# The opening of a two-layer attention kernel: own x first, more warm-up matmuls, and u's last products ahead of the turned maxima

## The diff under test

In words: block 4's x is loaded ahead of the two weights that make `w_u`, and its projection (`project_qk(1)`) and ACT's copy of it stand ahead of the product and copy of `w_u`; the opening warm-up has four matmuls in place of two; the row tiles 20 to 31 of the opening each have one more matmul of the same size just before them, into the same bank, which the real one overwrites; all of block 7's `project_u` stands ahead of `turn_max(0)`, in place of two quarters behind it; the last two of the four splits of u are made wholly by DVE (`take_u`), where ACT made the high part; and block 0's weights and factor move from ahead of the main loop to its steps 6 and 8.

```diff
--- before.py
+++ after.py
@@ -64,6 +64,8 @@
 SECOND = NW - SUB // 2
 
 
+WARM_FROM, ROW_WARM = 20, 1
+
 TILES = []
 for step in range(NOWN * KT + SKEW):
     if step < NOWN * KT:
@@ -142,6 +144,8 @@
 
 
 
+plan("act", 6, "weights", 0)
+plan("dve", 8, "factor", 0)
 plan_maximum(NOWN, spread(by_query(NOWN), [SLOT[0, j] for j in range(SKEW - 7)], ROWS_AT))
 for p in range(NOWN):
     for unit in (p, NOWN + p):
@@ -385,9 +389,10 @@
 
             eng.dma_start(w_all_sb[:, :, :], w_all).then_inc(wqk_in, 16)
             load_x(ARRIVAL[0])
+            load_x(ARRIVAL[1])
             eng.dma_start(w_vn_sb[:, :, :], w_vn).then_inc(wu_in, 16)
             eng.dma_start(w_fgh_sb[:, :, :], w_fgh).then_inc(wu_in, 16)
-            for i in range(1, NBLK):
+            for i in range(2, NBLK):
                 load_x(ARRIVAL[i])
             for i in range(3):
                 load_xt(i)
@@ -514,6 +519,8 @@
                 keys, block_at = (ks1, unit - LAYER1) if layer1 else (ks, unit)
                 if layer1 and s == 0:
                     eng.wait_ge(fg_ok, fg_steps(max(stacked(c), stacked(block_at))))
+                for _ in range(ROW_WARM if WARM_FROM <= k < FIRST_ROWS else 0):
+                    eng.matmul(row_bank(k), qs[0:STACK, 0:P], keys[0:STACK, at(c)], start=True, stop=True)
                 eng.matmul(row_bank(k), qs[0:STACK, block_at * QB + s * P:block_at * QB + (s + 1) * P],
                            keys[0:STACK, at(c)], start=True, stop=True).then_inc(rows_psum, 1)
 
@@ -706,10 +713,11 @@
 
             eng.wait_ge(zeroed, 1)
             zeros = nm_cols[:, :, :, :].rearrange("p a s k -> p (a s k)")[:, 0:QB]
-            for _ in range(2):
+            for _ in range(4):
                 eng.matmul(mx[:, 0, :], zeros[:, 0:P], zeros, start=True, stop=True)
             eng.wait_ge(wqk_in, 16)
             project_qk(0)
+            project_qk(1)
 
             eng.wait_ge(wu_in, 16 * 2)
             for ct in range(CT):
@@ -718,7 +726,6 @@
                                     w_fgh_sb[:, k, D:3 * D], start=(ct == 0 and k == 0),
                                     stop=(ct == CT - 1 and k == CT - 1), skip_group_check=True)
             mm.then_inc(wu_psum, 1)
-            project_qk(1)
 
             k = 0
             for i in range(NBLK):
@@ -731,17 +738,14 @@
                 for s in range(SUB):
                     row_tile(k)
                     k += 1
-                for s in range(SUB if i < NBLK - 1 else SUB // 2):
+                for s in range(SUB):
                     project_u(i, s)
             eng.wait_ge(ident_ok, 2)
             eng.wait_ge(zeroed, ZEROED)
             eng.wait_ge(ks_ones, 1)
             turn_max(0)
-            project_u(NBLK - 1, 2)
             for t in range(AHEAD):
                 scores(t)
-                if t == 1:
-                    project_u(NBLK - 1, 3)
             eng.wait_ge(w_in, 16 * W_LOADS)
             for t in range(NT):
                 if t + AHEAD < NT:
@@ -884,9 +888,9 @@
                       "h_take": h_take, "take_sums1": take_sums1, "decay": decay_of, "take_first": take_first}
 
             stack_hi(0)
+            stack_hi(1)
             eng.wait_ge(wu_psum, 1)
             eng.activation(w_u[:, :, :], acc_own[:, 0, 0:CT * 2 * D], ACT.Copy).then_inc(wu_ok, 1)
-            stack_hi(1)
             k = 0
             for i in range(NBLK):
                 if i + 2 < NBLK:
@@ -896,13 +900,9 @@
                     k += 1
                 if i in (2, 4):
                     split_u(i // 2 - 1)
-            weights(0)
             put_max(0)
-            split_u(2)
             for t in range(AHEAD):
                 exps(t)
-                if t == 1:
-                    split_u(3)
                 if t >= AHEAD - SPLIT_AHEAD:
                     hi(t - AHEAD + SPLIT_AHEAD)
             for t in range(NT):
@@ -950,6 +950,18 @@
                                       acc_own[:, m % 2, half * C:(half + 1) * C].rearrange("p (t d) -> p t d", t=SUB),
                                       u_st[:, tiles, 0:2 * D].bitcast(F32), ALU.subtract).then_inc(u_ok, 1)
 
+            def take_u(m):
+                eng.wait_ge(u_psum, m + 1)
+                for half in range(2):
+                    n = ARRIVAL[2 * m + half]
+                    tiles = slice(n * SUB, (n + 1) * SUB)
+                    from_psum = acc_own[:, m % 2, half * C:(half + 1) * C].rearrange("p (t d) -> p t d", t=SUB)
+                    single_port_copy(u_st[:, tiles, 0:2 * D], from_psum.rearrange("p t (d a) -> p t d a", a=1))\
+                        .then_inc(u_hi, 1)
+                    eng.wait_ge(u_hi, 2 * m + half + 1)
+                    eng.tensor_tensor(u_st[:, tiles, 2 * D:4 * D], from_psum, u_st[:, tiles, 0:2 * D].bitcast(F32),
+                                      ALU.subtract).then_inc(u_ok, 1)
+
             def rowmax(k):
                 unit, s, c = ROWS[k]
                 eng.wait_ge(rows_psum, k + 1)
@@ -1097,14 +1109,12 @@
                 if i in (2, 4):
                     split_u(i // 2 - 1)
             maximum(0)
-            split_u(2)
+            take_u(2)
+            take_u(3)
             eng.wait_ge(w_in, 16 * W_LOADS)
             eng.tensor_scalar(gbo[:, :], b_o_sb[:, :], gam[:, 1:2], None, ALU.mult).then_inc(const_ok, 1)
             eng.wait_ge(const_ok, 2)
-            factor(0)
             for t in range(AHEAD):
-                if t == 1:
-                    split_u(3)
                 if t < SPLIT_AHEAD:
                     split(t)
             for t in range(NT):
```

## What the kernel has to compute

```python
def layer0(x, q_weight, k_weight, v_weight, gamma):        # x: (4, 256, 4096)
    q = einsum('dc,bcn->bdn', q_weight, x)                 # 32 rows
    k = einsum('dc,bcn->bdn', k_weight, x)
    v = einsum('oc,bcn->bon', v_weight, x)                 # 256 rows
    attn = softmax(einsum('bdi,bdj->bij', q, k), axis=-1)
    return gamma[0] * einsum('bcj,bij->bci', v, attn) + x

def layer1(x, wf, bf, wg, bg, wh, bh, wv, bv, gamma):
    f, g, h = (einsum('bcn,oc->bon', x, w) + b[:, None] for w, b in ((wf, bf), (wg, bg), (wh, bh)))
    attn = softmax(einsum('bcq,bck->bqk', f, g), axis=-1)
    x0 = einsum('bck,bqk->bcq', h, attn)
    return (einsum('bcn,oc->bon', x0, wv) + bv[:, None]) * gamma[0] + x

out = layer1(layer0(x, ...), ...)
```

## Baseline

| what | value |
| --- | --- |
| median of 3 runs | 633.63 us (633.43 to 636.36) |
| the profiled execution | 634.26 us; span 632.5 us on the slowest core, 629.0 to 632.5 over the eight |
| granted TensorE clock, mean of each core | 0.962 to 0.973 |
| busy on the slowest core | PE 595.6 us (94%), ACT 479.0 (76%), DVE 446.0 (71%), POOL 416.9 (66%) |
| chain that ended last, by engine | PE 74%, DVE 11%, ACT 10%, issue 3%, DMA 1% |

### Its profile

One profiled execution on the slowest core, in us unless ns is written; L12 is line 12 of the kernel. 1 busy time (PEld: TensorE's weight loads), 2 busy tenths in 40 slices (PEclk: granted clock), 3 DMA queues, 4 the chain that ended last, 5 costly groups with the idle time before them and its releaser, 6 DMA issues.

```text
span 632.5 us, 7853 instructions; the slowest of 8 cores (629.0 to 632.5 us)
## 1 busy us (share of the span) xinstructions
PE 595.6 (94%) x2546; PEld 401.6 (63%) x2546; DVE 446.0 (71%) x756; ACT 479.0 (76%) x1044; POOL 416.9 (66%) x343
## 2 busy tenths in 40 slices
PE   6999989999989999998999999999979999999896
PEld 3777667677767767775877777687746444444342
DVE  1895888887877778767788777478458747778332
ACT  1997889999889999879989978967658435445561
POOL 3266887985457868776778857675739357447593
PEclk9995999999999999999999999999999799999999
DMA  8910000000000000000000000000000000000001
GB/s 217 310 61 2 0 1 1 1 1 1 0 2 0 2 1 1 1 2 0 1 1 1 0 2 0 1 1 2 0 1 1 1 0 2 17 18 18 17 18 50
DMA packets 5032, 11.87 MB, mean 19 GB/s; under 512 B 800, under 2 KB 1152, under 8 KB 4480
## 3 DMA queue, kind: packets, MB, share of 16 engines
q1 hardware_dynamic: 4992, 11.37, 5.8%
HBM read 9.28 MB, written 2.10 MB: 18 GB/s over the span
## 4 chain that ended last, share of the span: by engine, by line
PE 74%; DVE 11%; ACT 10%; issue 3%; DMA 1%; SPq 0%; ACTq 0%
PE mx L517 12%; PE acc_own L565 8%; PE st L545 8%; PE acc_own L566 8%; PE acc_own L567 8%; PE acc L658 7%; DVE negmax L956 7%; PE acc L580 4%; PE acc L581 4%; ACT mx L798 3%; PE st L634 2%; PE acc_own L634 2%; PE aux L589 2%; ACT e_t L832 1%; DMA x_own<-in_x 1%
## 5 line engine op out<-in xcount | busy, mean ns | idle before, releaser
L455 POOL TENSOR_TENSOR p_lo<-e_t,p_hi 128x512 fp32r<-128x512 f32 x227 | 290.3, 1297 | 124.2 <-DVE p_hi L989 76.8
L956 DVE TENSOR_REDUCE negmax<-mx 128x1 f32<-128x512 f32 x368 | 247.5, 686 | 118.6 <-PE mx L517 117.0
L798 ACT ACTIVATE mx<-mx,negmax 128x512 f32<-128x512 f32 x240 | 160.3, 668 | 39.4 <-DVE negmax L956 36.5
L832 ACT ACTIVATE e_t<-st 128x512 f32<-128x512 f32 x256 | 153.9, 603 | 21.8 <-PE st L545 20.8
L517 PE MATMUL mx<-k_stack,q_stack 96*128 96x512 f32 x368 | 153.2, 434 | 13.8 <-ACT mx L798 9.8
L464 POOL TENSOR_TENSOR s<-e 128x512 f32<-128x512 f32 x64 | 81.8, 1313 | 51.9 <-PE acc L664 51.7
L989 DVE TENSOR_REDUCE p_hi<-e_t 128x512 fp32r<-128x512 f32 x159 | 107.3, 676 | 4.9 <-ACT e_t L832 4.9
L517 PEld LDWEIGHTS mx<-k_stack,q_stack 96*128 96x128 f32 x368 | 70.9, 193 | 61.1 <-ACT mx L798 27.0
L565 PE MATMUL acc_own<-p_hi,xt_hi 128*128 128x512 f32 x256 | 108.3, 423 | 1.0 <-DVE y L1012 1.0
L545 PE MATMUL st<-q_stack,k_stack 98*128 98x512 f32 x256 | 104.9, 411 | 3.3 <-ACT e_t L832 2.7
L566 PE MATMUL acc_own<-p_hi,xt_lo 128*128 128x512 f32 x256 | 102.1, 399 | 0.0
(11 more groups left out here) (128 smaller groups left out, 636.6 us busy)
## 6 DMA issues: line engine op xcount, KB each, us to landing
xt_raw<-in_xt SPq DMA_DIRECT2D x4, 1024.0 KB, 20.0
x_own<-in_x SPq DMA_DIRECT2D x4, 512.0 KB, 11.1
x_oth<-in_x SPq DMA_DIRECT2D x4, 512.0 KB, 11.8
out<-y SPq DMA_DIRECT2D x8, 256.0 KB, 2.5
w_vn_sb<-in_w_vn SPq DMA_DIRECT2D x1, 256.0 KB, 6.0
w_v_sb<-in_w_v SPq DMA_DIRECT2D x1, 256.0 KB, 16.9
w_all_sb<-in_w_all SPq DMA_DIRECT2D x1, 160.0 KB, 3.3
w_fgh_sb<-in_w_fgh SPq DMA_DIRECT2D x1, 96.0 KB, 8.0
```

The lines of the kernel that those rows point to most:

```text
L455: eng.tensor_tensor(p_lo[:, t % RING, :], e_t[:, t % RING, :], p_hi[:, t % RING, :].bitcast(F32), ALU.subtract).then_inc(lo_ok["pool"], 1)
L798: eng.activation(row_bank(k), row_bank(k), ACT.Exp, bias=negmax[:, kind, s, c:c + 1], accum_out=lpart[:, kind, s, c:c + 1]).then_inc(rowsu ...
L832: eng.activation(e_t[:, t % RING, :], st[:, t % 2, :], ACT.Exp).then_inc(exp_ok, 1)
L956: eng.tensor_reduce(negmax[:, maxima_of(unit), s, c:c + 1], row_bank(k), AX.X, ALU.max, negate=True)\
```

## Forecast, written ahead of the run

PE was busy 94% of the span, but the opening's chain alternated between x's landing, PE and mostly ACT. Gains of 2.5 + 2.5 + 2.0 = 7.0 us off 633.6 gave 626.6 us, 8 times in 10 between 622.5 and 631.0.

## On the chip

The kernel now needs 0.55% less time.

The changed kernel takes 631.56 us (median of 8 runs, 631.24 to 632.42). The ratio to the kernel before, timed on the same chips, is 0.9945 with a 95% interval of 0.9932 to 0.9959. Of 633.6 us that is 3.5 us less, 2.6 to 4.3 by the interval, where 7.0 us less was forecast. (Two of the eight runs of the kernel before, near 644 us, were disturbed and count in no ratio.)

What follows compares the result with a forecast made beforehand.

Steps and rivals of the forecast that it cites:

- The clock, 2.5 us forecast: Opening from 44 us: added row matmuls fill PE's waits; 1.5 us there, 1 us for first tile steps at 60 to 65 us.
- the way to the other side: After the turned maxima: PE has too little work, clock stays low 15 us, opening's gain eaten, 635 us; no separate chance given.
- The start, 2.5 us forecast: Kernel start: two more warm-ups save about 1.8 us on block 0; with block 1's earlier projection, 2.5 us for both.
- ACT's path behind the last row sum, 2.0 us forecast: Before the first value sums: block 0's weights, two u splits and two groups of u matmuls leave the path, 2 us.
- Nothing gives it back: Behind the opening: nothing was to give back the 7.0 us gain except noise of the clock.

## Looking back

### Why the prediction was wrong

**The main cause of the outcome is the clock.** Twelve extra matmuls among the row tiles of the opening, which compute nothing that is kept, make nearly all of the gain. Added alone to the kernel before they give a ratio of 0.9948 (0.9934 to 0.9962), the whole change gives 0.9945 (0.9932 to 0.9959), and the change without them gives 1.0004 (0.9989 to 1.0019). Before, PE waited for ACT between the row tiles and was busy for 5.39 of the 6 us up to 44; at 44.8 us the granted clock fell to one half (1.2 of 2.4 GHz) and stayed there for 20.5 us. The waits that went ahead of the fall were short, 0.17 to 0.50 us each (PE of core 3 before the change; the idle time stands in brackets):

```profile
40.57 1.89 PE L499 MATMUL acc_own<-w_u,x_oth 128*128 128x64 f32 x16
42.96 1.08 PE L517 MATMUL mx<-k_stack,q_stack 96*128 96x512 f32 x2 [0.50 <-ACT mx L798]
44.21 0.49 PE L517 MATMUL acc<-k_stack,q_stack 96*128 96x512 f32 x1 [0.17 <-ACT acc L798]
44.88 0.80 PE L517 MATMUL aux<-k_stack,q_stack 96*128 96x512 f32 x1 [0.18 <-ACT aux L798]
```

With the row matmuls PE is busy for 6.00 of the 6 us up to 44, the clock holds until 51.1 us, and is low for 6.8. All cores show it: in the kernel before and in the change without the added matmuls, sixteen cores together, the clock fell between 40.3 and 47.6 us and was low for 17.1 to 20.5 us; in the 48 cores of the six kernels with them it fell between 48.2 and 54.2 us and was low for 6.8 to 10.2. The page "TensorE: Matmul & The Clock Gate" of the Trainium skill, section "Part 1: The HAM clock gate", says that the default state is the throttled one and activity releases it. These traces agree: the first four matmuls of the kernel take 3.78 us, and four with as many columns behind 6 us of unbroken work take 1.88.

The forecast was 626.6 us, a gain of 7.0 us; measured were 631.56 us and 3.5 us. The direction was right. Of the three terms of the sum the clock's was about right, the start's and ACT's were far too large, and one loss was put at nothing:

- **The clock, 2.5 us forecast.** About right. Take the stretch from the 28th of the opening's 32 row sums (ACT's sums of exponentials, one for each row tile) to the first value sum of the main loop. Without the added matmuls it is 2.5 us longer in the changed kernel; added alone to the kernel before they shorten it by 2.0. The split was not right: 1.25 us had been gained by the last row sum (1.5 forecast), and the first eight tile steps gained 0.06 us, not 1. The rest came between, where the transposes took 0.61 us for 1.06. The clock now falls among the first scores, so the first tile steps still run at the low rate. This is the way to the other side that the prediction named, a fall behind the turned maxima, but it lasts 6.8 to 10.2 us and not 15.
- **The start, 2.5 us forecast.** It is worth 0.8 us, the mean of four traced executions with the new start (x of the second block loaded and projected earlier, four warm-ups) against three with the old, which differ among themselves by up to 1.1 us. This step failed: the prediction took its prices from one core, the slowest, whose x landed at 8.5 us and whose four projection matmuls took 3.70 us. Over the eight cores x landed from 5.3 us on, the four took 3.11 us in the mean, and on a core whose x lands early two more warm-ups delay them. What is left of the gain also waits for the other blocks' x: on core 5 of the changed kernel PE stood idle for 0.46 us behind block 0 until block 4's x had landed.
- **ACT's path behind the last row sum, 2.0 us forecast.** It gave 0.5 us, by the moved products and splits of u (x times the folded value weights of layer 1). This step failed too: the 0.87 us that block 0's weights take (they rescale its partial row sums) were counted as if they stood in series with the block's maxima, which PE transposes and ACT puts below q ahead of the first scores, but they ran beside the transposes: with them put back ahead of the loop, the first exponential came no later (0.7 us gained from the last row sum to it, with or without). Busy time on the same engine isn't time on the chain when the next instruction waits for another engine.
- **"Nothing gives it back".** This step failed. Block 0's weights now take 0.86 us of ACT in tile step 6, and the next exponential comes 4.05 us behind the one before instead of 3.29. With the factor, which VectorE makes in step 8, the loss is 1.2 us: by the seventeenth exponential the lead over the kernel before falls from 4.07 to 2.87 us. All five kernels with weights and factor in the loop lose these 1.2 us there, the two with the row matmuls that keep them ahead of it lose 0.0. How the 1.2 us divide between the two isn't shown.

By the traces the terms add up to 2.5 + 0.8 + 0.5 - 1.2 = 2.6 us, at the lower end of the measured 2.6 to 4.3. Apart from the row matmuls that leaves 0.1 us, and the change without them did measure nothing. This agreement is in part luck, for at the low clock u's part doesn't give its 0.5 us: there the sixteen last products take 3.51 us ahead of the transposes, ACT waits 1.93 us for these, and from the 28th row sum to the first value sum that kernel loses 0.18 us against the kernel before. Its traced execution made up for it by a start 1.46 us ahead at the 28th row sum.

**What stays open.** The traced gains of the row matmuls are 2.0 and 2.5 us, their timed ones 3.3 (634 times 0.0052) and 3.7 us. The intervals, about 0.9 us to each side, nearly hold both. And chance enters behind the opening: short falls of the clock come on some cores and not on others. In the profiled execution of the kernel before, seven of eight cores lost 1.2 us to one, six of them near 296 us; in the changed kernel none did, but neither did any in the change without the row matmuls, whose time was that of before, while with weights and factor put back ahead of the loop seven did, and its time was that of the changed kernel. At the end of the kernel it went the other way. The last 12 us of core 3, first before the change, then the last 8 us after it:

```profile
620.00:632.00 12.00, 6.55 (x32) 2.30 (x27) 2.43 (x4) 0.60 (x1) 2.48 (x2) 1.00 0.12 44
```

```profile
620.00:628.00 8.00, 4.19 (x8) 1.35 (x6) 2.25 (x3) 0.00 (x0) 0.00 (x0) 0.57 0.17 66
```

Where the clock held until the last 0.8 us or to the end, the last exponential stood 15.5 to 15.8 us ahead of the end; where it fell 6.4 to 8.1 us ahead, 16.8 to 17.5. Before the change three of eight cores had the long form, after it seven. Every kernel tried had some of both ends, so they aren't pinned on a part of the change. What the falls add to the median wasn't settled, as each kernel was traced once. Nor was any number of added matmuls but twelve tried.

### What to carry to other kernels

When the clock's row of the profile shows a fall that starts where PE waits in short gaps for another engine, try first to fill the gaps with matmuls whose result is overwritten, before reordering anything: twelve of them, about 0.24 us each on an engine that was waiting anyway, did the work of the whole change here. Before moving an instruction off one place, ask which engine limits at both: 0.87 us that ran beside the transposes cost nothing, and the same 0.86 us in the loop put the next exponential back by 0.76 (1.2 together with the factor). Price the start of a kernel from all its cores, not the slowest, since what the slowest one shows there may be the landing of one transfer.

### What the runs showed of the hardware

- On core 3 of the kernel before, the clock fell at 44.8 us with no idle gap of PE over 0.50 us in the 6 us ahead of the fall, and PE busy by the profile for 5.13 of them. The largest gap ahead of the fall was 0.48 to 0.50 us on all eight cores.
- The same four cold matmuls behind the same two warm-ups took from 1.93 to 3.70 us by core and execution; an idle gap of 1.45 us ahead of them went with 1.93 us on one core, one of 1.14 us with 3.49 us on another of the same execution. Four warm-ups, with a gap of at most 0.12 us behind them, gave 1.88 to 1.93 us on all 32 cores of four kernels. The page "TensorE: Matmul & The Clock Gate" of the Trainium skill, section "Part 1: The HAM clock gate", says that the chip's window of activity runs freely and doesn't reset when the kernel starts, so that the number of cold matmuls varies from run to run. The rows agree, with 1.93 to 3.70 us for the same code.
- What a short fall of the clock (3.4 us) costs hangs on where it comes: in the kernel before, one near 296 us cost 1.2 us on six cores, and one at 291.5 us on a seventh cost nothing, nor did those between 184 and 189 us on six cores; one of 6.8 us at 184 us on the eighth cost 1.2. What sets them apart wasn't looked into.
